# Rows of a routed feed-forward turned three slots and staged two slots ahead, GpSimd making the shared units' low parts

**Profile.** How to read it: one execution, slowest core, us unless ns; L and a number is a source line. 1 busy time by engine, 2 the same in 40 slices (tenths; PEclk the granted TensorE clock), 3 DMA queues, 4 the chain that set the end, 5 groups by cost and what they waited for, 6 DMA issues and landing times.

```text
span 295.4 us, 5216 instructions
## 1 busy us (share of the span) xinstructions
PE 189.1 (64%) x1488; PEld 147.5 (50%) x1488; DVE 202.5 (69%) x548; ACT 136.3 (46%) x333; POOL 68.0 (23%) x71
## 2 busy tenths in 40 slices
PE   0699937999973633687767775868698958400000
PEld 0354413788852433365666774757597857300000
DVE  3997687488888888838856663656487666206895
ACT  3689656367764405123245543435254355420323
POOL 0000040000100000525535553000056647740000
PEclk9999995699996555759979998899999999955555
DMA  6945746264566000202212222000012213229811
GB/s 212 349 169 144 224 133 185 84 200 126 168 187 193 19 0 2 71 19 71 82 44 73 73 75 69 2 2 2 0 55 92 95 52 107 90 91 340 262 53 55
DMA packets 16874, 31.56 MB, mean 107 GB/s; under 512 B 2512, under 2 KB 9808, under 8 KB 16848
## 3 DMA queue, kind: packets, MB, share of 16 engines
q1 hardware_dynamic: 13776, 22.84, 24.9%
q0 software_dynamic: 3072, 8.39, 8.9%
HBM read 24.93 MB, written 6.29 MB: 106 GB/s over the span
## 4 chain that ended last, share of the span: by engine, by line
PE 35%; DVE 27%; DMA 11%; ACT 9%; issue 8%; ACTq 5%; POOL 2%; DVEq 1%; POOLq 0%; SPq 0%
PE bank L455 19%; DMA front<-in_experts 6%; ACTq L1401 5%; DVE w_lo L751 4%; PE bank L525 4%; DVE middle L1156 4%; PE bank L511 3%; DVE front L1026 3%; PE bank L490 2%; POOL choice_rows L432 2%; PE bank L576 2%; DVE rings L1053 2%; DMA out<-rings 2%; ACT rings L1431 1%; ACT w_hi L1211 1%
## 5 line engine op out<-in xcount | busy, mean ns | idle before, releaser
L1053 DVE TENSOR_SCALAR rings<-bank 128x512 f32<-128x512 f32 x36 | 24.9, 691 | 28.9 <-PE bank L455 28.9
L425 POOL DMA_INDIRECT logit_work<-x_rows,token x32 | 31.1, 973 | 52.5 <-PE bank L566 26.7
L432 POOL DMA_INDIRECT choice_rows<-cst,home x32 | 31.5, 984 | 50.3 <-DVE cst L1080 39.2
L751 DVE SCALAR_TENSOR_TENSOR w_lo<-front,w_hi 128x768 f16<-128x768 f32 x33 | 34.2, 1046 | 7.0 <-ACT w_hi L1211 6.8
L1380 ACT ACTIVATE rings<-bank 128x256 f16<-128x256 f32 x32 | 12.3, 384 | 51.8 <-PE bank L613 43.4
L455 PE MATMUL bank<-w_hi,oh 128*128 x128 | 25.3, 284 | 13.7 <-DVE oh L1047 13.4
L1211 ACT ACTIVATE w_hi<-front 128x768 f16<-128x768 f32 x33 | 27.7, 838 | 10.0 <-DMA front<-in_experts 9.8
L455 PE MATMUL bank<-w_hi,logit_work 128*128 x128 | 23.9, 275 | 6.5 <-DVE logit_work L1047 6.5
L1385 ACT ACTIVATE middle<-bank 128x256 f32 x64 | 24.4, 382 | 4.5 <-ACT middle L1385 4.5
L455 PE MATMUL bank<-rings,w_hi 128*128 128x128 f16 x256 | 25.5, 222 | 0.0
L455 PE MATMUL bank<-rings,w_lo 128*128 128x128 f16 x128 | 23.6, 222 | 0.0
(11 more groups left out here) (182 smaller groups left out, 460.3 us busy)
## 6 DMA issues: line engine op xcount, KB each, us to landing
front<-in_experts SPq DMA_DIRECT2D x33, 384.0 KB, 3.4
w_hi<-choice_rows SPq DMA_DIRECT2D x8, 512.0 KB, 7.3
front<-in_x SPq DMA_DIRECT2D x2, 512.0 KB, 4.6
x_rows<-z_sb SPq DMA_DIRECT2D x8, 128.0 KB, 3.3
out<-rings SPq DMA_DIRECT2D x8, 128.0 KB, 1.7
cst<-in_consts SPq DMA_DIRECT2D x1, 740.5 KB, 7.7
middle<-in_expand SPq DMA_DIRECT2D x1, 576.0 KB, 5.0
middle<-in_expand SPq DMA_DIRECT2D x1, 512.0 KB, 6.5
```

Source lines behind the costliest of these rows:

```text
L425: pool.indirect_dma_start(xg[:, j % AHEAD, :], None, x1_dram.ap(), bass.IndirectOffsetOnAxis(ap=token[:, j:j + 1], axis=0)).then_inc(gath[ ...
L432: pool.indirect_dma_start(y_dram.ap(), bass.IndirectOffsetOnAxis(ap=home[:, j:j + 1], axis=0), y_sb[:, j % 4, :], None).then_inc(homed[j % ...
L751: dve.scalar_tensor_tensor(out=w_lo[:, cols], in0=w_in[:, e % RING, :], scalar=UP, in1=w_hi[:, cols], op0=ALU.mult, op1=ALU.subtract).then ...
L1053: dve.tensor_scalar(gu[:, u % 2, :], bank[GU[u % 2]][:, :], ALPHA * UP, -ALPHA * UP, ALU.min, ALU.max).then_inc(clipped, 1)
```

**Old kernel.**

| | us |
|---|---|
| median of 3 runs | 298.34 |
| lowest and highest | 297.92, 299.06 |
| profiled execution, its own time | 297.18 |
| its span from the first to the last instruction | 295.4 |
| TensorE busy | 189.1 (64%) |
| VectorE busy | 202.5 (69%) |
| ScalarE busy | 136.3 (46%) |
| GpSimd busy | 68.0 (23%) |

**Reference program.**

```python
scores = jnp.sqrt(jax.nn.softplus(flat @ router_w.T))          # 1024 tokens x 32 experts
_, idx = jax.lax.top_k(scores + expert_bias, 4)                 # 4 experts for each token
topv = jnp.take_along_axis(scores, idx, axis=1)
topv = topv / (topv.sum(axis=-1, keepdims=True) + 1e-20)
# for each expert: g, u = clip(x @ wg.T), clip(x @ wu.T); out += p * (silu(g) * u @ wd.T)
out = out + _clamped_swiglu(flat, shared_gate_w, shared_up_w, shared_down_w)   # all tokens
x = _layernorm(x + out)
```

**Modification.** The block of pair p is now turned in slot p + 1 (three ahead of its use) and pair p is staged in slot p + 2 (two ahead), for p of 2 and more; pairs 0 and 1 keep slots p + 2 and p + 3. So slot 3 turns two blocks and slot 4 stages two pairs. In a slot VectorE's staging copies now come behind `gate_times_up`. GpSimd makes the low parts of all four shared units, ahead of its filling of the pad and of the gathers. TensorE does the gate and up products of shared units 0 and 1 before the token list, not after, and `step_rows_mm` right behind the list; VectorE does `step_rows` right behind `token_list`, `chosen_scores(0)` at the end of slot 1, and `homes` and `shares` at the end of slot 7. ScalarE reads its 16 values in one load.

```diff
+EARLY = 2
         def turned_in(slot):
-            pair = slot + 2 - SHARED
-            return range(twos_needed(pair - 1), twos_needed(pair)) if 0 <= pair < PAIRS else range(0)
+            pairs = [p for p in range(PAIRS) if slot == (p + 1 if p >= 2 else p + 2)]
+            return [b for p in pairs for b in range(twos_needed(p - 1), twos_needed(p))]
+        def staged_in(slot):
+            return [p for p in range(PAIRS) if slot == (p + 2 if p >= 2 else p + 3)]
...
+            for u in range(SHARED):
+                pool.wait_ge(xsh_ready, u + 1)
+                toks = slice(u * 2 * P, (u + 1) * 2 * P)
+                pool.tensor_tensor(xs[:, DC:2 * DC, toks], x1T[:, :, toks], xs[:, 0:DC, toks], ALU.subtract).then_inc(xsl_ready, 1)
...
             starts_mm()
-            token_list_mm()
             pe.wait_ge(wlo_ready, EW)
             pe.wait_ge(y1_ready, T)
             pe.wait_ge(x1t_ready, T)
             pe.wait_ge(r_dve, 6)
+            for u in range(EARLY):
+                shared_gate_up_mm(u)
+            token_list_mm()
+            step_rows_mm()
...
-                if s == 2:
-                    step_rows_mm()
+                if pair == 0:
                     pe.wait_ge(te_loaded, 2)
...
             list_operands()
-            low_shared(0)
             step_experts()
             token_list()
-            for u in range(1, SHARED):
-                low_shared(u)
+            step_rows()
             for s in range(LAST_SLOT):
-                if s == 1:
-                    homes()
-                    chosen_scores(0)
-                if s == 2:
-                    step_rows()
-                    shares()
                 if s < UNITS:
                     clip(s)
                 for b in turned_in(s - 1):
                     low_rows(b)
-                if SHARED <= s + 1 < UNITS:
-                    stage(s + 1)
                 if 1 <= s <= UNITS:
                     low_h_of(s - 1)
                 if s < UNITS:
                     gate_times_up(s)
+                for pair in staged_in(s):
+                    stage(SHARED + pair)
...
+                if s == 1:
+                    chosen_scores(0)
+                if s == SHARED + 3:
+                    homes()
+                    shares()
...
             def step_values(pair):
-                for p_ in range(pair, pair + BLOCK):
-                    _, rows_of[p_] = nc.values_load_multi_w_load_instructions(
-                        r_row[0:1, 2 * p_:2 * p_ + 2], engines=[mybir.EngineType.Activation], min_val=0, max_val=ROWS,
+                _, rows = nc.values_load_multi_w_load_instructions(
+                    r_row[0:1, 2 * pair:2 * (pair + BLOCK)], engines=[mybir.EngineType.Activation], min_val=0, max_val=ROWS,
```

More of the change, by code:

```diff
@@ L712, in _ @@
                     step_values(pair)
-                if s < SHARED:
+                if EARLY <= s < SHARED:
                     shared_gate_up_mm(s)
-                elif s < UNITS:
+                elif SHARED <= s < UNITS:
                     gate_up_mm(s, experts_of[pair])
@@ L1015, in homes @@
                 dve.tensor_copy(home[:, :], home_f[:, :]).then_inc(home_ready, 1)
[L1017 to L1021, removed]
             def low_rows(b):
@@ L1399, in step_values @@
             def step_values(pair):
-                for p_ in range(pair, pair + BLOCK):
-                    _, rows_of[p_] = nc.values_load_multi_w_load_instructions(
-                        r_row[0:1, 2 * p_:2 * p_ + 2], engines=[mybir.EngineType.Activation], min_val=0, max_val=ROWS,
-                        skip_runtime_bounds_check_because="the rows were bounded where they were counted")
+                _, rows = nc.values_load_multi_w_load_instructions(
+                    r_row[0:1, 2 * pair:2 * (pair + BLOCK)], engines=[mybir.EngineType.Activation], min_val=0, max_val=ROWS,
+                    skip_runtime_bounds_check_because="the rows were bounded where they were counted")
+                for i in range(BLOCK):
+                    rows_of[pair + i] = rows[2 * i:2 * i + 2]
             for s in range(LAST_SLOT):
```

**After the run.** Run time went down by 7.6%.

The changed kernel took 276.11 us (median of 4 runs, 275.73 to 276.48), the kernel before 298.70 us in the runs beside it (4 runs, 297.92 to 299.86). The ratio is 0.924, with a 95% interval of 0.920 to 0.928. The prediction was 270.5 us. Some executions of a kernel run in a slower state than the rest; times and ratios in this document are of the others. The profiled execution took 276.48 us; its span is 274.3 us against 295.4.

A forecast was written before the change was run, and what follows sets the result against it. A latency loop between TensorE and VectorE was taken to bound the kernel. Gains of 4.5 (start), 13.4, 4.2 and 4.7 us (slots) sum to 26.8 off the profiled 297.18, 270.4; predicted 270.5 us, range 264.0 to 279.0.

The forecast's parts named there:

- slot 6 begins: The start: slot 6 was to begin at 137.8 instead of 142.28, 4.5 us gained.
- slots 6 to 17: Eleven slots at TensorE's 2.75, plus 0.5 for `homes` and `shares`, 1.2 for TensorE's load: 31.95 against 45.4 us.
- slots 17 to 24: Seven slots at TensorE's 2.32, plus 1.2 for its load in slot 20: 17.45 against 21.65 us.
- slots 24 to 36: Twelve slots at 2.75, plus 1.2 end wait, 1.2 TensorE load, two ScalarE loads at 0.5: 36.4 against 41.1 us.
- slot 36 to the end: Last scatters, reading back and normalization: untouched by the change, as long as before.
- The harm of GpSimd's subtractions: Before the token list, GpSimd's subtractions hold up VectorE's routing chain: 2.3 us taken, bounds nothing and 4.
- no longer cold: At the 32 list products, a TensorE already kept busy was to save 1.0 us, an estimate.
- rival 5: Start: GpSimd's unmeasured instruction ahead of its subtractions takes over 50 us, list and gathers come late, kernel slower; chance 0.02.
- Rival 2: Start: GpSimd's subtractions cost 2 us each and run into VectorE's list operands, so the start gives nothing: 275; chance 0.09.
- rival 1: Blocks' slots: something other than TensorE paces them, such as late gather landings or silu: 2.8 us more, 273; chance 0.13.
- keep up: Slots 24 to 36: scatters need 2.5 us per slot, so they do not lag and the tail stays as long.
- rival 3: ScalarE's one load costs as much as the eight: about 8 us more over four slots, 279; chance 0.05.

The follow-up runs named there:

- e7: The changed kernel with no low part made by GpSimd, VectorE making all of them: 273.60 us, ratio 0.916 to the kernel before.
- e10: The changed kernel with TensorE's four register loads of 16 values made two of 32: 275.87 us, ratio 0.920 to the kernel before.
- e8: The changed kernel with eight buffers for scattered rows instead of four: 274.75 us, ratio 0.916 to the kernel before.
- a2: The changed kernel once more, unaltered, on the chip of some variants: 275.72 us, ratio 0.926 to the kernel before.
- e1: The kernel before with ScalarE's eight loads of two values made one of sixteen, nothing else changed: 286.78 us, ratio 0.957.
- e6: The changed kernel with GpSimd making the low parts of units 0 and 1 only, VectorE 2 and 3: 274.08 us, ratio 0.913 to the kernel before.

**Why the prediction was right, and where it was off.**

The direction, the range (264.0 to 279.0) and the main mechanism held: staging a slot earlier opened the loop between TensorE and VectorE, and TensorE then paces the slots. The central value was 5.6 us too low, and in the sum one term had a wrong reason and others were missing. Against the sum for the profiled execution (270.4) the miss is 6.1, of which 0.4 lies around the span (2.2 us of the execution instead of 1.8). Step by step:

| step | before | forecast | measured |
|---|---|---|---|
| slot 6 begins | 142.28 | 137.8 | 139.19 |
| slots 6 to 17 | 45.4 | 31.95 | 32.9 |
| slots 17 to 24 | 21.7 | 17.45 | 18.3 |
| slots 24 to 36 | 41.1 | 36.4 | 37.9 |
| slot 36 to the end | 45.0 | 45.0 | 46.0 |

**The start: 1.4 of the miss.** The harm of GpSimd's subtractions was forecast at 2.3, and the first gather came 2.15 later than before. The number held by luck: the standstill was 2.82, and 0.65 of it came back because VectorE no longer makes a low part ahead of the list, which the sum had left out. By the SBUF — State Buffer page, "Who interferes with whom", of the Trainium skill only VectorE instructions with two inputs in SBUF or in a two-port mode are held by GpSimd's reads. The rows agree with it for `score` (two inputs, 1.15 us instead of 0.29) and MAX8 (one input, 0.47 here and in e7). `topf` is a cast of one input that was held, 1.29 instead of 0.17; whether it ran in a two-port mode no row shows. The term that failed is the one I called an estimate, 1.0 for a TensorE "no longer cold": the list took 2.44 us as before. Its reason failed too, not only its size: e10's list took 2.44 at 0.94 of full clock, so no run shows this term at any clock. The first gather so came at 120.42 and not at 119.6. Slot 4 came 1.55 late at 131.95; the part beyond the gathers stands in slot 3, at VectorE's own load of 16 values (from 129.8), which the sum has at nothing. VectorE's copies come behind it, and TensorE waits 0.73 for them:

```profile
131.32 0.49 DVE L1052 COPY oh<-front 128x512 f16 x2 [0.79 <-issue]
```

That GpSimd's subtractions begin 0.2 us behind the high parts of unit 0 leaves rival 5 without ground: nothing was late because of its first instruction. Rival 2, 2 us for each subtraction, falls too: they took 1.15 to 1.20.

**Slots 6 to 17: 0.95.** The undisturbed slot is 2.63, better than the 2.75 taken. Three things took that back. `homes` and `shares` did not cost 0.5: VectorE's ten instructions from 146.21 to 148.27 took 2.06 and its clip came 4.34 behind the last one; the next two clips, 2.27 and 2.56 apart, won back 0.4, and 1.3 stayed. VectorE has 0.28 of slack in a slot, so most of what is put in there is seen. The clips of slots 10 to 12 came 3.18 and 3.06 apart, 1.0 more than two slots of 2.63. In these stand VectorE's load of 16 values, which the sum has at nothing, and TensorE's, counted at 1.2: by e10 it is 0.7 of the 1.0. TensorE waits 0.80 in slot 12; the row names VectorE's product, but that of slot 10 was done at 155.04, long before 157.82. And one gather landed after 4.06 us instead of 2.7: rival 1's mechanism, in one slot. The row shows a wait of 0.58, and the clips of slots 16 and 17 came 3.76 apart, 1.1 more than 2.63.

**Slots 17 to 24: 0.85.** TensorE's load in slot 20 is seen with 1.17 against a forecast of 1.2. The slots were taken at 2.32. The clips of slots 20 to 24 came 2.41 apart on average; the longest step is this one, 2.50:

```profile
187.07 0.69 DVE L1058 TENSOR_SCALAR rings<-bank 128x512 f32<-128x512 f32 x1 [0.45 <-PE bank L465]
...
189.57 0.69 DVE L1058 TENSOR_SCALAR rings<-bank 128x512 f32<-128x512 f32 x1 [0.49 <-PE bank L465]
```

Here the step was a TensorE slot with the block's four transposes taken off at their spacing; about 0.1 more a slot remains, and no run took it apart.

**Slots 24 to 36: 1.5.** TensorE's load in slot 28 is seen with 1.03, as forecast; ScalarE's two loads, counted with 1.0, leave 0.4 at most. I had carried the wait at the end over from before (1.2), and it became 3.46, because the scatters now run closer and one landed after 4.66 us. Scatters "keep up" was true of GpSimd's rate and left out the buffers that wait for landings. e8 shows the cause by taking it away, and in a2, the same kernel again, the wait is there too (five waits of 5.5 us in all, the longest 2.9).

**The tail: 1.0.** The last scatter is issued 11.6 behind slot 36 in both kernels; behind it stand 33.4 us before and 34.4 now. One output transfer in the chain took 5.26 before and 6.50 now, which the change does not touch.

**By edit**, the stage sums mix what the experiments separate: ScalarE's load alone is worth 11 to 13 us, the staging alone 12, and the start 0 to 2. The prediction named ScalarE's loads only in passing ("in this too") and priced them at about 8 in rival 3; e1 shows that their whole length stood on the path. In the kernel before `high_rows` and `high_h` of a slot come behind the loads, and the closed loop needs both.

**What to carry to other kernels.**

Where two engines each wait a little for the other in every slot, the period is a latency: find the copy that lies between them and make its input one slot earlier. Moving the copy's place in the order without its input coming earlier made this kernel 13% slower than doing both. When the loop is open, count again what was hidden in it: register loads, small one-time work put into a slot, and single late landings are then seen with half of their length and more, and forecasts from medians are too low by them. A clock that rises shortens only what the clock paces: look for a row of the same work at both levels before counting on it. Giving a second engine a share of the work pays only if the first engine doesn't stand still for it; here 2.6 us of VectorE's work went over, and 2.8 us of its time with it, at a place where it was the one waited for.

**What the runs showed of the hardware.**

A register load costs by its values only beyond a start: 0.49 us for 2 values on ScalarE, 1.09 for 16, and 2.2 for 32 on TensorE. From 16 to 32 values on TensorE (1.19 to 2.23) it is 0.065 each; eight loads of 2 cost 3.9 on ScalarE.

GpSimd's subtraction of 128 x 512 float32 and float16 took 1.15 to 1.20 us each (4.58 for four, which overlap a little), VectorE's 0.65. Its first began 0.2 us behind its input, after 22 us of idling. A cast of 16 numbers with one input stood still for GpSimd's subtraction, 1.29 us instead of 0.17 (0.17 again in e6, where GpSimd was done by then), while MAX8 with one float32 input beside it did not.

Gathers of 128 rows land 2.7 us after they are issued and scatters 2.4 (medians), and single ones later (3.16, 4.06, 4.66 in one execution), with the DMA engines at 0.23 to 0.28 of their time. Which one is late differs between executions.

Thirty-two products of 32 columns, each with weights of its own, took 2.38 to 2.47 us in all profiles, at granted clocks from 0.50 to 0.94. TensorE's granted clock fell from 1.00 to 0.52 and 0.50 behind the bursts of ScalarE's loads in slots 7 and 15 of the kernel before, after TensorE had been idle for 2.34 and 3.20 us in one piece. It stayed at 1.00 behind the bursts in slots 23 and 31, and through slots 6 to 17 where one load took their place.
